# One attention and expert block on one core: gate sides stored one by one, and another order of the setup on every engine

## The chip, the cores and the metric

One core of a Trainium2 chip runs the whole kernel. The time is that of one execution on the device, in microseconds. Three runs of the kernel before took 1215.5, 1217.54 and 1218.06 us; the median is 1217.54.

## The reference, cut to what matters

8192 tokens of 128 features (128 sequences of 64) go through cross attention with 16 heads and then through a mixture of eight experts and a shared one. What the setup prepares is the part that does not depend on the tile: the folded weights, and the gates that come from the boxes.

```
emb = box_relational_embedding(boxes)          # sin and cos of 100 * pos, for every pair of boxes
g = relu(einsum('bnmd,hd->bhnm', emb, Wg) + bg)
q = layernorm(x) @ Wq.T + bq ; k = ctx @ Wk.T + bk ; v = ctx @ Wv.T + bv
a = q k^T / sqrt(64)                           # by head
mn = softmax(log(clip(g, 1e-6)) + a)
x = x + (mn v) @ Wo.T + bo
x = x + experts(layernorm(x))                  # two of eight, and the shared one
```

pos holds log ratios of distances and of box sizes. The sine and cosine of a difference of log sizes is a sum of products of a part of the query box and a part of the key box: those key parts, weighted by the gate weights, are the "gate sides" below.

## The kernel before

The attention goes over 64 tiles of 128 tokens (two sequences each), t, with u = t % 2 and i = t // 2 as buffer and round. `run_pairs` (L64) writes out the first four and last tiles and loops over the rest. All five engines have an instruction stream of their own, written by hand; they wait for each other by semaphores, and each runs strictly in the order of its text. SP issues all loads and stores of this stage.

**The gate sides.** There are five rows f in each of three arrays `side[k]` (L139), each of 4 x 320 bf16 a partition. Row 4 holds the bias. Rows 0 to 3 hold a key side f, in three parts so that bf16 products come near f32: side[0] and side[1] hold the same high half, side[2] the rest. The last 64 of each 320 columns hold the query waves (high, low, high). A side is made in five steps:
- `weigh(f)` on GpSimd (L276): first product `pa`, waits until side f - 1 is summed
- the second product `pb` on VectorE (L379), waits for the same
- the sum or difference `kf` on VectorE (L387, L389)
- `side_high(f)` on ScalarE (L585): two copies to bf16 from `kf`, which it reads with a stride of four elements, into side[0] and side[1]
- `side_low(f)` on VectorE (L391): `kf` less side[0], into side[2], after the first of the two copies

When all are there, SP stores the three arrays to device memory, 1600 KB each (L243), waits for all of it (L246), and only then enters its loop, in which it loads for each tile its rows of the gate sides in four pieces (L252), x again for the residual (L256), and x and ctx of the tile after next (L204, L205). The two arrays side[0] and side[1] lie where x2 of the attention goes, so the first `add_out` (L427) waits for the stores as well.

**Distances.** For each pair of tiles j: `differences` (GpSimd, L269) of key centres that SP loads (`load_keys`, L198), `squares` and `logs` (ScalarE), `clip` and `fractions` (VectorE), `waves` (ScalarE), then `feature_turn` (TensorE, L667).

**Tokens.** VectorE takes the moments of x (L396, L402); `norm_x` (GpSimd, L283) makes 1/sqrt(variance), x normed, and its high and low half; SP turns these halves with a transposing transfer (`turn_x`, L207). `split_ctx` (L301) does the halves of ctx.

**Weights.** `amap` (query and key weights) is split by a copy on ScalarE (L618) and a subtraction on VectorE (L495). Eight copies spread the value bias (L483); TensorE folds the value and output weights with it (L658, L664) into `yb` and `maps`; VectorE makes `ybias` (L506) and the low half of `bmap` (L508).

TensorE then does `map_keys(0)`, four groups into a ring of three banks, emptied by `keys_out` (VectorE, L407), and enters the loop: scores, feature turn and probabilities turned of the tile before, keys of the tile after, gates, outputs, values. On VectorE, the body takes the row maxima of the scores (L517), then waits for x of tile t + 2 (L400), before it goes on with the scores.

The setup's order is the plain text of each block: SP L215 to L246, GpSimd L323 to L343, VectorE L434 to L511, ScalarE L606 to L627, TensorE L655 to L769. The line that ends it on SP:

```
for k in range(3):
    sp.dma_start(qk[:, 5 * k:5 * (k + 1)].rearrange("b r g n -> b (r g n)"), side[k].rearrange("p f g n -> p (f g n)")).then_inc(qk_st, 16)
sp.wait_ge(dif_s, 2)
load_keys(2)
sp.wait_ge(qk_st, 48)
```

Of the kernel before, what the change touches and what calls it, by code (L numbers as in the profile page):

```python
# [20 lines left out]
ACT = mybir.ActivationFunctionType  # L21
X = mybir.AxisListType.X

P = 128
# [3 lines left out]
HP = H // 2  # L28
NB = 4
# [61 lines left out]
def attention_block(nc, w, d, ktab, qk, T):  # L91
# [31 lines left out]
    TAIL = 3  # L123
    with ExitStack() as c:
# [69 lines left out]
        def _(sp):  # L194
# [7 lines left out]

            def load_inputs(t, u):
                sp.dma_start(xt[:, u, :], d["x"][at(t, P), :]).then_inc(x_ld[u], 16)  # L204
                sp.dma_start(ct[:, u, :], d["ctxT"][:, at(t, P)]).then_inc(c_ld[u], 16)  # L205
# [26 lines left out]
            sp.dma_start(kron[:, :], d["kron"]).then_inc(cld, 16)  # L232
            sp.wait_ge(dif_s, 1)
            load_keys(1)
            for t in range(2):
                turn_x(t, t)
            sp.wait_ge(part_s, 5)
            sp.wait_ge(bias_s, 8)
            sp.wait_ge(one_s, 3)
            sp.wait_ge(khi_s, 8)  # L240
            sp.wait_ge(klo_s, 4)
            for k in range(3):
                sp.dma_start(qk[:, 5 * k:5 * (k + 1)].rearrange("b r g n -> b (r g n)"), side[k].rearrange("p f g n -> p (f g n)")).then_inc(qk_st, 16)  # L243
            sp.wait_ge(dif_s, 2)
            load_keys(2)
            sp.wait_ge(qk_st, 48)  # L246
# [21 lines left out]
        def _(pool):  # L268
# [14 lines left out]
            def norm_x(t, u, i):  # L283
# [4 lines left out]
                pool.tensor_tensor(rs[:, u, :], var[:, u, :], w["minus_half"][:, :], ALU.pow).then_inc(rstd, 1)  # L288
                pool.wait_ge(rstd, 2 * t + 2)
# [36 lines left out]
            for k in range(3):  # L326
                pool.memset(side[k][:, 4, :, 256:320], 1.0).then_inc(one_s, 1)
            pool.wait_ge(wave_s, 2)
            pool.wait_ge(gld, 16)
            weigh(0)  # L330
            differences(0)
            weigh(1)
# [4 lines left out]
            weigh(2)  # L337
            weigh(3)
            for t in range(2):
                norm_x(t, t, 0)  # L340
                split_ctx(t, t, 0)
# [3 lines left out]
            def body(t, u, i, first, last):  # L345
                if u == 0 and exists(i + 2):
                    differences(i + 2)
                if not beyond(t + 2 if isinstance(t, int) else t):
                    norm_x(t + 2, u, i + 1)
# [8 lines left out]
        def _(dve):  # L358
# [16 lines left out]
            def gate_side(f):  # L375
                c, s = f // 2, f % 2
                if f:
                    dve.wait_ge(key_s, f)
                dve.tensor_tensor(pb[:, :, :], wave[:, c, s:s + 1, :].to_broadcast([P, H, S]),  # L379
                                  gw[:, 6 + c, :].unsqueeze(2).to_broadcast([P, H, S]), ALU.mult).then_inc(second_s, 1)  # L380
                if f >= 2:
# [45 lines left out]
            def add_out(t, u):  # L427
                dve.wait_ge(y_s, t + 1)
                dve.wait_ge(xb_s, t + 1)
                if early(t, 1):  # L430
                    dve.wait_ge(qk_st, 48)
# [45 lines left out]

            dve.wait_ge(wave_s, 2)
            gate_side(0)
            dve.wait_ge(qld, 16)  # L480
            clip(0)
            for j in range(HP):
                dve.tensor_copy(bvs[:, j, :], bcols[:, 2, j:j + 1].to_broadcast([P, P])).then_inc(spread, 1)  # L483
# [4 lines left out]
            side_low(0)  # L488
            gate_side(1)
# [3 lines left out]
            fractions(0)  # L493
# [3 lines left out]
            gate_side(2)  # L497
            for t in range(2):
                tile_stats(t, t, 0)
                mean_of(t, t)  # L500
            side_low(2)
            gate_side(3)
            side_low(3)
            dve.wait_ge(cld, 32)
            dve.wait_ge(folded, 1)
            dve.tensor_tensor(ybias[:, :], yb, bob[:, :], ALU.add).then_inc(ydone, 1)  # L506
            dve.wait_ge(high, 2)
            dve.tensor_tensor(bmap[:, 1, :], maps, bmap[:, 0, :], ALU.subtract).then_inc(low, 1)  # L508
            clip(1)
            keys_out(0)  # L510
# [54 lines left out]
        def _(act):  # L565
# [19 lines left out]
            def side_high(f):  # L585
                act.wait_ge(key_s, f + 1)
                for k in range(2):
                    act.activation(side[k][:, f, :, 0:256], kf[:, f % 2].rearrange("p h (m g) -> p g (h m)", g=NB), ACT.Copy).then_inc(khi_s, 1)
# [24 lines left out]
            act.activation(wave[:, :, 1, :], babs[:, :, :], ACT.Sin, bias=w["quarter"][:, 0:1], scale=-SIN_SCALE).then_inc(wave_s, 1)  # L613
            side_high(0)
# [1072 lines left out]
```

## Time and profile before

| | |
|---|---|
| median of three runs | 1217.54 us |
| the profiled execution | 1218.23 us |
| its span | 1216.5 us |
| TensorE, matmuls | busy 1058.7 us, 87% |
| VectorE | busy 972.3 us, 80% |
| ScalarE | busy 808.3 us, 66% |
| GpSimd | busy 695.3 us, 57% |
| transfers | 84.33 MB, mean 69 GB/s |

The profile calls TensorE's matmuls PE and its weight loads PEld, VectorE DVE, ScalarE ACT, GpSimd POOL, SyncE SP; a q behind the name is the engine's queue of issued transfers. The shares are averages over stages that differ: the setup takes the first 5 to 6% of the span, the attention up to about 60%, and the routing, the experts and the combination the rest. An instruction's duration can hold time in which it had begun but could not go on.

### The profile page before, as it was taken

What the parts mean: (1) busy time and instruction counts of PE and PEld (TensorE: products, weight loads), DVE (VectorE), ACT (ScalarE), POOL (GpSimd) and SP (SyncE); (2) the same over time, 40 slices, a digit from 0 to 9 for tenths busy, and PEclk for the clock granted to TensorE, in tenths of its full rate; (3) what the DMA queues carried; (4) which work ended last, traced back from release to release, by engine and by line L of the source; (5) the groups of instructions that cost most, each with busy time, mean ns of one, the idle gap of its engine ahead of it and who ended that gap; (6) DMA issues with size and microseconds to landing.
All of it is one profiled execution on the core that took longest, in us unless ns stands there. A gap on an engine that the chain in (4) does not pass through costs nothing. (4 is left out here: it accounts for less than half of the span.)

```text
span 1216.5 us, 49800 instructions
## 1 busy us (share of the span) xinstructions
PE 1058.7 (87%) x17892; PEld 854.0 (70%) x17911; DVE 972.3 (80%) x1802; ACT 808.3 (66%) x1434; POOL 695.3 (57%) x963
## 2 busy tenths in 40 slices
PE   2269999999999999999999994667787999999768
PEld 1248888887878888888878773555565888898723
DVE  6758988888888889888888876847587678888637
ACT  4547777777777777777777755667765555555456
POOL 3436565555555565655555541777774577777700
PEclk9679999999999999999999997569799999999979
DMA  3332111111111111111111104643231444444367
GB/s 111 125 88 43 39 40 37 39 39 38 42 34 42 38 42 36 40 37 39 39 39 41 33 20 138 145 96 69 75 88 34 72 96 91 93 92 93 54 181 234
DMA packets 181335, 84.33 MB, mean 69 GB/s; under 512 B 110350, under 2 KB 174865, under 8 KB 180884
## 3 DMA queue, kind: packets, MB, share of 16 engines
q1 hardware_dynamic: 172564, 66.59, 23.0%
q0 software_dynamic: 8704, 16.87, 4.8%
q8 instruction: 40, 0.66, 0.2%
q14 instruction: 27, 0.22, 0.1%
HBM read 38.33 MB, written 28.26 MB: 55 GB/s over the span
## 5 line engine op out<-in xcount | busy, mean ns | idle before, releaser
L314 POOL TENSOR_TENSOR logits<-logits,inverse_sums 128x512 f32<-128x512 f32 x128 | 136.2, 1085 | 163.2 <-DVE inverse_sums L544 163.2
L604 ACT ACTIVATE mapped_values<-ring_psum 128x512 f32<-128x512 f32 x256 | 152.8, 597 | 105.2 <-PE ring_psum L706 95.5
L880 POOL DMA_INDIRECT results_dram<-e_y,e_numbers x144 | 158.4, 1100 | 70.4 <-issue 42.6
L896 ACT ACTIVATE e_hidden<-e_up_psum,up_biases 128x256 f32<-128x256 f32 x288 | 112.8, 474 | 98.8 <-PE e_up_psum L925 94.1
L706 PE MATMUL ring_psum<-value_map_parts,ctxT_parts 128*64 128x512 bf16 x1536 | 178.0, 381 | 0.0
L411 DVE TENSOR_TENSOR keys_and_queries<-ring_psum,bias_cols 128x512 f32<-128x512 f32 x256 | 164.8, 682 | 2.8 <-PE ring_psum L692 0.8
L1076 POOL DMA_INDIRECT slots_dram<-m_rows,rows_to_fill x128 | 133.1, 1040 | 51.8 <-issue 37.2
L706 PEld LDWEIGHTS ring_psum<-value_map_parts,ctxT_parts 128*64 128x64 bf16 x1536 | 89.4, 111 | 64.8 <-issue 1.8
L517 DVE TENSOR_REDUCE row_maximum<-scores_and_gates_psum 128x8 f32<-128x512 f32 x128 | 82.5, 686 | 57.9 <-PE scores_and_gates_psum L720 57.9
L759 PE MATMUL out_psum<-mapped_values,probs_turned_sb 128*64 128x128 f32 x2048 | 125.9, 276 | 0.7 <-ACT probs_turned_sb L599 0.7
L759 PEld LDWEIGHTS out_psum<-mapped_values,probs_turned_sb 128*64 128x64 f32 x2048 | 110.5, 137 | 11.7 <-issue 10.8
L937 PE MATMUL e_down_psum<-expert_parts,e_hidden_parts 128*128 x1728 | 108.2, 219 | 1.6 <-DVE e_y L854 1.6
L937 PEld LDWEIGHTS e_down_psum<-expert_parts,e_hidden_parts 128*128 128x128 bf16 x1728 | 102.2, 98 | 3.9 <-issue 2.2
L690 PE MATMUL ring_psum<-xT_parts,key_query_weight_parts 128*128 128x128 bf16 x512 | 90.7, 221 | 13.8 <-DVE keys_and_queries L411 13.8
L923 PE MATMUL e_up_psum<-e_T,expert_parts 128*128 128x256 bf16 x288 | 79.8, 277 | 15.3 <-DMA e_T<-slots_dram 9.7
L690 PE MATMUL ring_psum<-ctxT_parts,key_query_weight_parts 128*128 128x128 bf16 x512 | 90.5, 221 | 2.6
L691 PE MATMUL ring_psum<-xT_parts,key_query_weight_parts 128*128 128x128 bf16 x512 | 90.6, 221 | 0.0
L692 PE MATMUL ring_psum<-xT_parts,key_query_weight_parts 128*128 128x128 bf16 x512 | 90.6, 221 | 0.0
L691 PE MATMUL ring_psum<-ctxT_parts,key_query_weight_parts 128*128 128x128 bf16 x512 | 90.2, 220 | 0.0
L867 DVE TENSOR_TENSOR e_hidden_parts<-e_hidden,e_hidden_parts 128x1024 bf16<-128x1024 f32 x72 | 88.2, 1225 | 2.5
L692 PE MATMUL ring_psum<-ctxT_parts,key_query_weight_parts 128*128 128x128 bf16 x512 | 90.2, 220 | 0.0
L538 DVE SCALAR_TENSOR_TENSOR logits<-scores_and_gates_psum,logits 128x1024 f32<-128x1024 f32 x64 | 78.3, 1224 | 9.0 <-PE scores_and_gates_psum L737 5.5
(220 smaller groups left out, 2893.0 us busy)
## 6 DMA issues: line engine op xcount, KB each, us to landing
c_results<-results_dram SPq DMA_DIRECT2D x16, 512.0 KB, 4.0
gate_sides_tile<-gate_sides_dram SPq DMA_DIRECT2D x256, 18.8 KB, 1.7
x_tile<-in_x SPq DMA_DIRECT2D x64, 64.0 KB
ctxT_tile<-in_ctxT SPq DMA_DIRECT2D x64, 64.0 KB, 1.9
key_centres<-key_table_dram SPq DMA_DIRECT2D x64, 64.0 KB, 3.9
x_again<-in_x SPq DMA_DIRECT2D x64, 64.0 KB, 1.8
out<-c_out SPq DMA_DIRECT2D x16, 256.0 KB, 3.5
gate_sides_dram<-x_sb SPq DMA_DIRECT2D x2, 1600.0 KB, 9.1
```

The lines of the kernel that those rows point to most:

```text
L314: pool.tensor_tensor(z[:, u, heads, :], z[:, u, heads, :], inv[:, u, heads].unsqueeze(2).to_broadcast([P, HP, S]), ALU.mult).then_inc(p_s, 1)
L411: dve.tensor_tensor(kp[:, heads, :], ring[(n + 2) % 3][:, :, :], biases[:, heads].unsqueeze(2).to_broadcast([P, HK, P]), ALU.add).then_inc ...
L604: act.activation(vp[:, n // 2, n % 2 * K4:(n % 2 + 1) * K4, :], ring[n % 3][:, :, :], ACT.Copy).then_inc(ve_s, 1)
L690: pe.matmul(out, amap[:, 0, cols], of[:, u, 0, :], start=True, stop=False)
L691: pe.matmul(out, amap[:, 0, cols], of[:, u, 1, :], start=False, stop=False)
L692: mm = pe.matmul(out, amap[:, 1, cols], of[:, u, 0, :], start=False, stop=True)
L706: mm = pe.matmul(out, cT[:, u, cpart, toks], bmap[:, bpart, e * HP * P + n % 2 * BANK:e * HP * P + (n % 2 + 1) * BANK], start=(k == 0), st ...
L759: mm = pe.matmul(AO[toks, :], pT[:, j, toks], vp[:, b, j, :], start=(j == 0), stop=(j == HP - 1))
L880: pool.indirect_dma_start(results, bass.IndirectOffsetOnAxis(idn[:, q, k:k + 1], 0), y[:, q, k, :], None, bounds_check=2 * T * P - 1, oob_ ...
L896: ins = act.activation(hid[:, u, j, :], ph[:, u, j, :], ACT.Gelu, bias=w["up_bias"][:, bass.ds(e, 1), j:j + 1].rearrange("p e j -> p (e j)"))
L937: mm = pe.matmul(pd[:, k, 0:P], hidp[:, q % 4, n, j, toks], weights, start=(j == 0 and n == 0 and weights is hi), stop=(j == FB - 1 and we ...
L1076: pool.indirect_dma_start(slots, bass.IndirectOffsetOnAxis(dest[:, k, c * Q + q:c * Q + q + 1], 0), row[:, c % R, q, k, :], None).then_inc ...
```

## The change

- SP stores each gate side f by three transfers of its own (row f of each array, 320 KB each) as soon as its copies and its low part are there, 15 transfers in all for 3. The wait before the loop is for 240 counts instead of 48. The bias row (4) goes out between sides 1 and 2. The turning of x of tile 0 stands between the stores of sides 0 and 1, that of tile 1 between those of sides 2 and 3; before, both stood ahead of all stores.
- ScalarE makes the second high half from the first, in bf16 and in one run, behind a wait for the first.
- GpSimd takes over the eight copies that spread the value bias. `norm_x` is cut in two, with `inverse_deviation` its first part; the tokens of tile 0 come before `weigh(2)`, `differences(0)` after `weigh(1)`, the three bias copies after `weigh(2)`.
- VectorE: the moments of tile 0 come before the waves; `second_product` is cut from `gate_side` and comes right after the side before is summed; the casts of the waves and their copies come before the first sum; `clip(0)`, `fractions(0)` and `keys_out(0)` are moved later or ahead of `clip(1)` as shown.
- ScalarE: the copy of the key and query weights comes first, side 1 before the squares and logs of pair 0, `waves(0)` after the copy of the value map.
- TensorE: `map_keys(0)` before `feature_turn(0)`.

Nothing else of the kernel differs. The diff, with the indentation cut by eight:

```diff
--- before.py
+++ after.py
@@ -121,6 +121,7 @@
...
     TAIL = 3
+    STORED = 3 * 5 * 16
@@ -200,6 +201,15 @@
...
+    def store_rows(f):
+        for k in range(3):
+            sp.dma_start(qk[:, 5 * k + f].rearrange("b g n -> b (g n)"), side[k][:, f].rearrange("p g n -> p (g n)")).then_inc(qk_st, 16)
+
+    def store_side(f):
+        sp.wait_ge(khi_s, 2 * f + 2)
+        sp.wait_ge(klo_s, f + 1)
+        store_rows(f)
+
@@ -230,20 +240,21 @@
...
     sp.dma_start(kron[:, :], d["kron"]).then_inc(cld, 16)
+    sp.wait_ge(part_s, 5)
+    store_side(0)
...
     load_keys(1)
-    for t in range(2):
-        turn_x(t, t)
-    sp.wait_ge(part_s, 5)
+    turn_x(0, 0)
+    store_side(1)
...
     sp.wait_ge(one_s, 3)
-    sp.wait_ge(khi_s, 8)
-    sp.wait_ge(klo_s, 4)
-    for k in range(3):
-        sp.dma_start(qk[:, 5 * k:5 * (k + 1)].rearrange("b r g n -> b (r g n)"), side[k].rearrange("p f g n -> p (f g n)")).then_inc(qk_st, 16)
+    store_rows(4)
+    store_side(2)
+    turn_x(1, 1)
+    store_side(3)
...
     load_keys(2)
-    sp.wait_ge(qk_st, 48)
+    sp.wait_ge(qk_st, STORED)
@@ -280,12 +291,14 @@
...
-    def norm_x(t, u, i):
+    def inverse_deviation(t, u):
...
         pool.tensor_tensor(rs[:, u, :], var[:, u, :], w["minus_half"][:, :], ALU.pow).then_inc(rstd, 1)
+
+    def norm_x(t, u, i):
@@ -325,20 +338,26 @@
...
         pool.memset(side[k][:, 4, :, 256:320], 1.0).then_inc(one_s, 1)
+    pool.wait_ge(qld, 16)
+    for j in range(HP):
+        pool.tensor_copy(bvs[:, j, :], bcols[:, 2, j:j + 1].to_broadcast([P, P])).then_inc(spread, 1)
...
     weigh(0)
+    inverse_deviation(0, 0)
+    weigh(1)
     differences(0)
-    weigh(1)
+    norm_x(0, 0, 0)
+    split_ctx(0, 0, 0)
+    weigh(2)
...
                          bpart[:, k, :].unsqueeze(1).unsqueeze(3).to_broadcast([P, NB, H, 16])).then_inc(bias_s, 1)
-    weigh(2)
     weigh(3)
-    for t in range(2):
-        norm_x(t, t, 0)
-        split_ctx(t, t, 0)
+    inverse_deviation(1, 1)
+    norm_x(1, 1, 0)
+    split_ctx(1, 1, 0)
@@ -346,6 +365,7 @@
...
         if not beyond(t + 2 if isinstance(t, int) else t):
+            inverse_deviation(t + 2, u)
@@ -372,12 +392,15 @@
...
-    def gate_side(f):
+    def second_product(f):
...
                           gw[:, 6 + c, :].unsqueeze(2).to_broadcast([P, H, S]), ALU.mult).then_inc(second_s, 1)
+
+    def gate_side(f):
+        s = f % 2
@@ -428,7 +451,7 @@
...
         if early(t, 1):
-            dve.wait_ge(qk_st, 48)
+            dve.wait_ge(qk_st, STORED)
@@ -475,39 +498,41 @@
...
+    tile_stats(0, 0, 0)
+    mean_of(0, 0)
     dve.wait_ge(wave_s, 2)
-    gate_side(0)
-    dve.wait_ge(qld, 16)
-    clip(0)
-    for j in range(HP):
-        dve.tensor_copy(bvs[:, j, :], bcols[:, 2, j:j + 1].to_broadcast([P, P])).then_inc(spread, 1)
+    second_product(0)
...
     dve.tensor_tensor(qlo[:, :, :], waves, qhi[:, :, :], ALU.subtract).then_inc(part_s, 1)
-    side_low(0)
-    gate_side(1)
...
         dve.tensor_copy(side[k][:, 0:4, :, 256:320], part[:, :, :].unsqueeze(2).to_broadcast([P, 4, NB, S])).then_inc(part_s, 1)
-    fractions(0)
+    gate_side(0)
+    second_product(1)
+    side_low(0)
+    gate_side(1)
+    second_product(2)
+    tile_stats(1, 1, 0)
+    mean_of(1, 1)
...
     side_low(1)
-    gate_side(2)
-    for t in range(2):
-        tile_stats(t, t, 0)
-        mean_of(t, t)
-    side_low(2)
-    gate_side(3)
-    side_low(3)
...
     dve.tensor_tensor(ybias[:, :], yb, bob[:, :], ALU.add).then_inc(ydone, 1)
+    clip(0)
+    gate_side(2)
+    second_product(3)
+    fractions(0)
+    side_low(2)
+    gate_side(3)
...
     dve.tensor_tensor(bmap[:, 1, :], maps, bmap[:, 0, :], ALU.subtract).then_inc(low, 1)
+    side_low(3)
+    keys_out(0)
     clip(1)
-    keys_out(0)
@@ -584,8 +609,9 @@
...
         act.wait_ge(key_s, f + 1)
-        for k in range(2):
-            act.activation(side[k][:, f, :, 0:256], kf[:, f % 2].rearrange("p h (m g) -> p g (h m)", g=NB), ACT.Copy).then_inc(khi_s, 1)
+        act.activation(side[0][:, f, :, 0:256], kf[:, f % 2].rearrange("p h (m g) -> p g (h m)", g=NB), ACT.Copy).then_inc(khi_s, 1)
+        act.wait_ge(khi_s, 2 * f + 1)
+        act.activation(side[1][:, f, :, 0:256], side[0][:, f, :, 0:256], ACT.Copy).then_inc(khi_s, 1)
@@ -611,16 +637,16 @@
...
     act.activation(wave[:, :, 1, :], babs[:, :, :], ACT.Sin, bias=w["quarter"][:, 0:1], scale=-SIN_SCALE).then_inc(wave_s, 1)
+    act.wait_ge(kld, 32)
+    act.activation(amap[:, 0, :], wkq, ACT.Copy).then_inc(high, 1)
     side_high(0)
+    side_high(1)
...
     logs(0)
-    act.wait_ge(kld, 32)
-    act.activation(amap[:, 0, :], wkq, ACT.Copy).then_inc(high, 1)
-    side_high(1)
-    waves(0)
...
     act.activation(bmap[:, 0, :], maps, ACT.Copy).then_inc(high, 1)
+    waves(0)
@@ -764,8 +790,8 @@
...
     pe.wait_ge(cld, 32)
+    map_keys(0, 0, 0, True)
     feature_turn(0, 0, 0)
-    map_keys(0, 0, 0, True)
...
     def body(t, u, i, first, last):
```

## Rows read from the trace of the kernel before

**Rows 1.** Windows of 10 us: busy us by engine, granted clock, transfer share, GB/s.
```profile
core 0: us, PE busy (x) PEld busy (x) DVE busy (x) ACT busy (x) POOL busy (x), PEclk, DMA share, GB/s
...
60.00:70.00 10.00, 0.00 (x0) 0.00 (x0) 0.00 (x0) 0.00 (x0) 0.61 (x1) 0.54 0.55 187
70.00:80.00 10.00, 7.59 (x136) 4.70 (x140) 7.09 (x12) 6.16 (x10) 4.59 (x8) 0.61 0.30 69
```

**Rows 2.** Timeline of SP's queue: start us, us, engine, line, transfer.
```profile
51.18 0.90 SPq L243 DMA_DIRECT2D gate_sides_dram<-x_sb  x2
52.12 1.21 SPq L243 DMA_DIRECT2D gate_sides_dram<-gate_sides_third  x1
...
66.18 1.71 SPq L252 DMA_DIRECT2D gate_sides_tile<-gate_sides_dram  x4
...
68.43 0.38 SPq L204 DMA_DIRECT2D x_tile<-in_x  x1
...
77.13 1.21 SPq L213 DMA_TRANSPOSE xT_parts<-x_parts  x1
```

**Rows 3.** Waits up to 75 us of SP and VectorE: total us, times, longest.
```profile
SPq L71 <- POOL x_parts L299: 30.7, 2, 27.2
...
DVE bn L400 <- DMA x_tile<-in_x: 13.0, 1, 13.0
```

**Rows 4.** A window of 40 us of the attention's loop, columns as in rows 1.
```profile
400.00:440.00 40.00, 39.83 (x846) 32.07 (x842) 35.76 (x57) 29.70 (x47) 22.68 (x40) 1.00 0.17 40
```

**Rows 5.** VectorE's timeline in the setup; idle time before, with releaser, in brackets.
```profile
9.06 1.23 DVE L379 TENSOR_TENSOR second_product<-waves,gate_weight_rows 128x1024 f32<-128x1024 f32 x1 [0.83 <-ACT waves L613]
...
17.66 0.79 DVE L361 TENSOR_TENSOR distances<-distances,least_distances 128x256 f32<-128x256 f32 x1 [4.35 <-ACT distances L568]
18.37 3.69 DVE L483 COPY value_bias_spread_sb<-bias_cols 128x128 f32<-128x128 f32 x8
...
27.32 2.13 DVE L492 COPY x_sb<-query_low 128x1024 bf16<-128x1024 bf16 x1
29.37 0.41 DVE L492 COPY gate_sides_third<-query_high 128x1024 bf16<-128x1024 bf16 x1
...
46.15 1.96 DVE L393 TENSOR_TENSOR gate_sides_third<-key_side,x_sb 128x1024 bf16<-128x1024 f32 x1 [2.08 <-ACT x_sb L588]
...
48.23 2.27 DVE L508 TENSOR_TENSOR value_map_parts<-scores_and_gates_psum,value_map_parts 128x2048 bf16<-128x2048 f32 x1
51.51 0.42 DVE L361 TENSOR_TENSOR distances<-distances,least_distances 128x256 f32<-128x256 f32 x1 [1.01 <-ACT distances L568]
51.85 2.05 DVE L411 TENSOR_TENSOR keys_and_queries<-ring_psum,bias_cols 128x512 f32<-128x512 f32 x3
...
70.28 0.29 DVE L400 BATCH_NORM_STATS2 bn<-x_tile 128x6 f32<-128x128 f32 x1 [12.98 <-DMA x_tile<-in_x]
```

**Rows 6.** GpSimd's timeline in the setup and in the first tiles.
```profile
9.12 2.93 POOL L280 TENSOR_TENSOR first_product<-waves,gate_weight_rows 128x1024 f32<-128x1024 f32 x1 [7.32 <-ACT waves L613]
...
16.26 1.90 POOL L280 TENSOR_TENSOR first_product<-waves,gate_weight_rows 128x1024 f32<-128x1024 f32 x1
18.11 2.21 POOL L335 COPY x_sb<-bias_parts 128x1024 bf16<-128x1024 bf16 x2
...
39.74 2.19 POOL L288 TENSOR_TENSOR rstd<-var_eps,minus_half 128x1 f32<-128x1 f32 x1
...
49.66 0.29 POOL L306 CAST ctxT_parts<-ctxT_tile 128x128 bf16<-128x128 f32 x1
...
73.10 0.81 POOL L293 TENSOR_SCALAR x_norm<-x_tile,mean_var,rstd 128x128 f32<-128x128 f32 x1 [0.24 <-POOL rstd L288]
```

**Rows 7.** ScalarE's timeline.
```profile
44.11 3.91 ACT L588 ACTIVATE x_sb<-key_side 128x1024 bf16<-128x1024 f32 x2 [0.91 <-DVE key_side L389]
...
71.73 1.06 ACT L637 ACTIVATE logits<-logits 128x1024 f32<-128x1024 f32 x1 [13.39 <-DVE logits L523]
```

**Rows 8.** Windows of 2 us after the stores have landed.
```profile
66.00:68.00 2.00, 0.00 (x0) 0.00 (x0) 0.00 (x0) 0.00 (x0) 0.43 (x1) 0.50 0.21 39
68.00:70.00 2.00, 0.00 (x0) 0.00 (x0) 0.00 (x0) 0.00 (x0) 0.18 (x1) 0.50 0.35 88
```

## The prediction

> **What bounds the kernel now.** I read first the windows by stage, because the change touches only the setup. Once the loop over the tiles runs, the tensor engine is busy 39.83 of 40 us [rows 4]: nothing can be gained there, and work that enters the loop earlier leaves it earlier by the same amount. The setup is the opposite: from 60 to 70 us TensorE, VectorE and ScalarE do nothing at all, and it is full again only in the following window [rows 1]. Then the timeline of SP's queue says what they wait for. The three stores of the gate sides are issued at 51.18, 51.6 and 52.12 us, and the first load of a gate tile, behind the wait for all of them, at 66.18; the x tile of the third tile is queued behind that, at 68.43 [rows 2]. The waits agree: VectorE sits 13.0 us on that x tile, and SP sat 30.7 us on the x parts, of which 27.2 for the first tile, ahead of the stores in its queue [rows 3]. VectorE resumes at 70.28 [rows 5]. So the path to the loop is: four gate sides are built one after the other, the last low part ends at 46.15 + 1.96 = 48.11 [rows 5], the x parts of tile 1 hold SP until 51.18, the stores take 51.18 to 66.1, and 4.1 us later VectorE starts on the loop. TensorE's clock stands at its low level of 1.2 GHz (granted 0.54 and 0.61) around this hole [rows 1]; it does so after any idle stretch of some us, before and after, so I put no gain on it.
>
> **The stores.** 14.9 us now, from the first issue to the landing of the last, for 3 x 1600 KB. Afterwards five groups of three go out, 320 KB each; four of them leave while the next sides are computed, and only the last (983 KB in all) stands on the path. Taking 1.85 us as the fixed part (x tile, issued at 68.43, VectorE released at 70.28 [rows 2, 5]), the rest scales by five: (14.9 - 1.85)/5 + 1.85 = 4.5 us. Bounds: 14.9/5 = 3.0 and 3.0 + 1.85 = 4.85. The twelve more issues cost SP 12 x 0.43 = 5.2 us (0.90 for two [rows 2]), of which nine fall before side 2 is ready and the last three are in the 4.5.
>
> **The build-up of the sides.** Its prices: a product or sum of 1024 elements on VectorE 1.23, a low part 1.96, the two weight subtractions 2.27 each, small ones 0.42 or less, a keys_out piece 0.68 [rows 5]; a weigh on GpSimd 1.90, a bias copy 1.1, the longest step of norm_x 0.81, the others and those of split_ctx about 0.3 to 0.4 [rows 6]; a high part on ScalarE 1.96 (two took 3.91) [rows 7]. Now VectorE loses time to its own order: it waits 4.35 us for the squares before clip(0), then gives 3.69 us to the value-bias copies before it takes up side 1 [rows 5].
>
> The second high half now reads the bf16 first half in one run instead of the strided key side: between 1.06 (1024 elements in one run [rows 7]) and 1.96; I take 1.06, as it is that access. It starts behind the first (no cost on VectorE, whose low part waits for the first alone), and so frees ScalarE 0.9 us a side.
>
> **VectorE and GpSimd against each other.** A weigh started at 9.12 beside VectorE's product of 9.06 takes 2.93 instead of 1.90 [rows 5, 6]; a clip beside a weigh takes 0.79 where it takes 0.42 alone, and a bf16 copy beside a weigh 2.13 where it takes 0.41 [rows 5]; a step on a single column of GpSimd takes 2.19 us beside a low part [rows 6]. The two take turns. I replay the new order with this: a long instruction of one holds the other's, small ones slip in between. The Trainium skill (SBUF — State Buffer, Who interferes with whom) states it as an exclusive lock for the whole instruction, for copies in the two-port modes and for a tensor_tensor with two SBUF inputs against GpSimd's reads. By that, the bias copies would hold VectorE too, which is the second rival.
>
> **The replay** (us from the span's start, both engines' orders read off the diff). The waves are there at 9.04 [rows 5]. The value-bias copies move to GpSimd, ahead of its first weigh, about from 5 to 7.5 us: eight of 128x128, 0.29 each by the cast of that size [rows 6], hidden in its idle time before 9.12 (7.32 us in its row). Without that cover they would cost 2.3. But they run beside VectorE's short box instructions, which lead to the waves: 0 to 2 us, I take 0.5, added at the end. The moments of tile 0 fit before 9.04.
> - Product 0 to 10.3; weigh 0 to 12.05; the casts of the waves are held by it, and with three copies end at 13.8; sum 0 to 15.0, against 13.3 now. Here the new order costs 1.7.
> - High half 0 to 17.0. Product 1 holds weigh 1, which ends at 18.1; low 0 then 18.1 to 20.0; differences(0) takes GpSimd to 20.6 and holds sum 1 to 21.8. Store 0 leaves at 20.
> - Product 2 to 23.1, moments of tile 1, low half of the key weights 23.9 to 26.1, low 1 to 28.1 (store 1). Meanwhile GpSimd gets its five steps of norm_x and split_ctx of tile 0 in between, to 28.5; weigh 2, now queued behind them, ends at 30.5. Out bias and clip(0) hide there.
> - Sum 2 to 31.8, product 3 to 33.0. Bias copies to 33.6 (store of row 4), weigh 3 to 35.6 with the fractions around it to 36.3; low 2 to 38.2 (store 2); sum 3 to 39.3; low half of the value map 39.2 to 41.4, under which ScalarE makes high half 3 to 41.3; low 3 to 43.4.
> - With the 0.5: 43.9, where it is 48.11 now.
>
> What else might be later: x parts of tile 1 (turn_x(1) stands before the last store) are ready about 41.1 and their transpose takes 1.21 to issue [rows 2], so SP is free at 42.4, 1.0 us before low 3. If that cover went, each us on GpSimd's norm_x(1) would cost one. khi of side 3 comes at 42.4 with the second copy at 1.06, at 43.3 with 1.96: nothing in both. differences(1) may hold load_keys(2) to 45, which delays only the issue of the gate loads, behind the landing anyway. map_keys(0) is freed from the features and from the low side part; its fourth piece waits for keys_out(0), now behind low 3: 43.9 + 4 x 0.7 + some 1.5 of matmuls, then clip, fractions and row maxima: about 50. VectorE would wait for the x tile until 52.5 (below), so 2.5 us of cover. In the loop inverse_deviation directly precedes norm_x: nothing changes.
>
> **The sum.** Stored at 43.9 + 4.5 = 48.4 instead of 66.1; the 4.1 us to VectorE's start follow as now: 52.5 instead of 70.28. Gain 17.7. The profiled execution took 1218.23 us (span 1216.5), 0.69 above the median of the three, 1217.54. 1218.23 - 17.7 = 1200.5; against the median 1199.8.
>
> **The rivals.**
> - *No turns taken* (the engines only wait for semaphores). The casts then end at 12.1, sum 0 at 13.3, low 1 at 24.3, low 2 at 30.5, sum 3 at 31.7, low 3 at 37.5, stored at 42.0 with 4.5 and 40.5 with 3.0: gains 24.1 to 25.6, 1193.4 or 1191.9. Against it stand the four stretched rows.
> - *Turns in full*: the bias copies (1.1 each) also alternate with VectorE. Sum 2 goes to 32.8, product 3 to 35.0, weigh 3 to 38.3, low 2 to 41, low 3 to 46.3, with 0.5 46.8; stored 51.3: gain 14.8, 1202.7. With the full 2 us at the head, 4.85 for the store and 1 us for small steps that do hold: 1205.6. For it: the rule cited; the first value-bias copy, which alone makes up a good part of the 3.69 us beside the bias copies [rows 5, 6]. Against: the seven others ran beside the later bias copies.
> - *The smaller pieces are slow.* The rows are 2560 B instead of 12800 B. At the 88 GB/s of the window in which gate and x tiles are loaded [rows 8], the last side takes 11 us: gain 11.2, 1206.3.
> - *Slower than before.* The same mechanism decides from 983 KB/22.2 us = 44 GB/s down: then the last store lands after 66.1. At 39 GB/s, the rate of the neighbouring window of gate loads [rows 8], it takes 25.2 us, lands at 69.1, and the kernel comes to 1220.5. Against it: those windows hold few bytes in flight, a store here has 128 pieces over all partitions.
> - *The sooner start gives nothing*: it is lost again in the loop, on key centres or a gate tile that are not there yet. Within 0.2%, 1217.5. With TensorE at 39.83 of 40 us [rows 4] there is no slack in which it could vanish.
>
> **How the numbers follow.** Forecast 0.47; turns in full 0.25; no turns 0.18; slow pieces but still faster 0.05; lost in the loop 0.03; slower 0.02. What a measurement can tell from no change is 0.2%, 2.4 us. Faster 0.95, same 0.03, slower 0.02. The range takes in the first three and the middle of the fourth: 1192.5 to 1206.5, about 9 in 10 of the chance by these cases, one of which I keep for errors of the replay.
>
> **What would show it.** In the changed profile: five groups of stores, the last issued near 44 us and landed 4 to 5 us later; low 3 ending near 43.9; two high halves of about 2.0 and 1.1; the three casts of the waves stretched beside weigh 0; the gate-tile load near 48.4 and VectorE's bn_stats of the third tile near 52.5, after which all engines repeat the old loop 17.7 us sooner. The forecast is wrong if low 3 comes at 47 (turns in full) or 38 (none), if SP's last group of stores leaves well after low 3 (turn_x(1) has become the wait), if VectorE waits at 50 for something other than the x tile, or if a first matmul of the loop shifts by another amount than the whole kernel.

## The result, and the profile after

The changed kernel takes 1203.34 us, the median of four runs (1201.39 to 1205.45), against 1217.24 for the kernel before, also of four. The ratio is 0.9891, with a 95% interval of 0.987 to 0.9912: 13.9 us faster. Run again beside other kernels it took 1201.58 against 1215.91, a ratio of 0.9884 (0.9868 to 0.9901). The profiled execution was the slowest of its four: 1205.45 us, with a span of 1203.7.

First SP's queue, as in [rows 2] (start us, us, engine, line, transfer), from the profile of the changed kernel:

```profile
19.88 0.82 SPq L206 DMA_DIRECT2D gate_sides_dram<-x_sb  x2
...
39.20 0.81 SPq L206 DMA_DIRECT2D gate_sides_dram<-x_sb  x2
40.06 0.46 SPq L206 DMA_DIRECT2D gate_sides_dram<-gate_sides_third  x1
41.94 1.17 SPq L223 DMA_TRANSPOSE xT_parts<-x_parts  x1
44.41 0.81 SPq L206 DMA_DIRECT2D gate_sides_dram<-x_sb  x2
45.27 0.46 SPq L206 DMA_DIRECT2D gate_sides_dram<-gate_sides_third  x1
45.78 1.51 SPq L201 DMA_DIRECT2D key_centres<-key_table_dram  x2
48.32 1.71 SPq L263 DMA_DIRECT2D gate_sides_tile<-gate_sides_dram  x4
...
50.58 0.38 SPq L214 DMA_DIRECT2D x_tile<-in_x  x1
```

The stores of side 0 leave at 19.88. Those of side 2 are issued at 39.20 and the last group at 44.41, where the kernel before issued all three stores at 51.18. The first gate tile is loaded at 48.32 (it was 66.18): the last group has landed 3.9 us after its first issue, where the three big stores took 14.9. The turning of x of tile 1 ends at 41.94 + 1.17 = 43.1, ahead of the group behind it. The x tile of the third tile is issued at 50.58 (68.43).

VectorE's timeline, for [rows 5]:

```profile
9.14 1.23 DVE L399 TENSOR_TENSOR second_product<-waves,gate_weight_rows 128x1024 f32<-128x1024 f32 x1 [0.20 <-ACT waves L639]
10.28 1.99 DVE L506 CAST query_high<-waves 128x256 bf16<-128x256 f32 x1
...
13.78 1.22 DVE L410 TENSOR_TENSOR key_side<-first_product,second_product 128x1024 f32<-128x1024 f32 x1
...
29.88 1.86 DVE L410 TENSOR_TENSOR key_side<-first_product,second_product 128x1024 f32<-128x1024 f32 x1 [1.96 <-POOL first_product L291]
31.77 1.94 DVE L399 TENSOR_TENSOR second_product<-waves,gate_weight_rows 128x1024 f32<-128x1024 f32 x1
33.64 1.25 DVE L389 SCALAR_TENSOR_TENSOR turns<-distances,turn_offsets 128x256 f32<-128x256 f32 x1
...
42.38 1.96 DVE L416 TENSOR_TENSOR gate_sides_third<-key_side,x_sb 128x1024 bf16<-128x1024 f32 x1
...
54.29 0.29 DVE L423 BATCH_NORM_STATS2 bn<-x_tile 128x6 f32<-128x128 f32 x1 [3.89 <-DMA x_tile<-in_x]
```

The first product starts at 9.14, 0.08 later than before. The cast of the waves takes 1.99 us beside the first weigh; sum 0 ends at 15.0. The last low part ends at 44.34 (48.11). VectorE goes on at 54.29 (70.28), but that is 3.7 us after the x tile's issue, where it was 1.85 before.

GpSimd's timeline, for [rows 6], and then ScalarE's, for [rows 7]:

```profile
4.99 2.29 POOL L343 COPY value_bias_spread_sb<-bias_cols 128x128 f32<-128x128 f32 x8 [3.18 <-DMA bias_cols<-in_bias_cols]
...
27.59 2.09 POOL L291 TENSOR_TENSOR first_product<-waves,gate_weight_rows 128x1024 f32<-128x1024 f32 x1
29.63 3.01 POOL L355 COPY x_sb<-bias_parts 128x1024 bf16<-128x1024 bf16 x2
...
34.58 2.07 POOL L291 TENSOR_TENSOR first_product<-waves,gate_weight_rows 128x1024 f32<-128x1024 f32 x1
```

```profile
40.30 2.04 ACT L612 ACTIVATE x_sb<-key_side 128x1024 bf16<-128x1024 f32 x1 [0.46 <-DVE key_side L412]
42.36 1.06 ACT L614 ACTIVATE x_sb<-x_sb 128x1024 bf16<-128x1024 bf16 x1
```

The eight value-bias copies take 2.29 us in GpSimd's idle time. The first two bias copies take 3.01 us where [rows 6] have 2.21. The second weigh shown, weigh 3, starts at 34.58. The second high half takes 1.06 us, the first 2.04.

Two windows, with the columns of [rows 1, 4]: busy us of TensorE's matmuls and weight loads, VectorE, ScalarE and GpSimd, the granted clock, the transfers' share, GB/s:

```profile
60.00:70.00 10.00, 10.00 (x208) 7.89 (x206) 8.52 (x16) 7.77 (x11) 5.58 (x10) 0.93 0.16 39
...
400.00:440.00 40.00, 39.82 (x847) 32.00 (x848) 35.68 (x58) 30.30 (x47) 23.60 (x41) 1.00 0.16 40
```

From 60 to 70 us, where three engines did nothing, TensorE is now busy for all 10.00. In the loop nothing has changed: 39.82 of 40 us, where [rows 4] have 39.83.

TensorE starts again at its lower clock in both kernels: the granted clock is 0.50 from 70 to 75 us before and from 55 to 60 us now, and it is 1.00 from 80 us before and from 65 us now. So it neither gives nor takes in the difference.

The time that was won can be followed through the trace. The scores of the second tile start at 62.95 instead of 79.09, 16.1 us sooner. At the routing, VectorE takes the reciprocal of the variances at 767.84 instead of 783.90, still 16.1 sooner, and the first expert result is at 935.90 instead of 952.17, 16.3 sooner. But the results are read back only 12.6 us sooner (1150.29 instead of 1162.91), and the span ends 12.8 us sooner. Between the first expert result and the read-back this execution lost 3.6 us.

### The profile page after: what moved, and what is told of

Read it like the earlier page. It is cut to its first block and busy times, and to the rows that moved or that the text cites. A ratio compares the mean times of both kernels' runs of the same rounds, so it can differ in the third digit from the quotient of the medians.

```text
span 1203.7 us, 49814 instructions
## 1 busy us (share of the span) xinstructions
PE 1060.2 (88%) x17892; PEld 855.4 (71%) x17911; DVE 977.2 (81%) x1794; ACT 805.6 (67%) x1434; POOL 709.4 (59%) x971
```

## The experiments

Each states its place in the setup by three times: the end of low 3, the first gate load, and VectorE's moments of the third tile (changed kernel: 44.34, 48.32, 54.29). These repeat to some tenths of a microsecond, while whole runs of one kernel lie up to 5.3 us apart.

**1. Both kernels once more**, without an edit.

> The changed kernel once more, unaltered, to see what repeats. In its first trace every instruction up to the routing runs 16.1 us earlier than before, and the last results are read only 12.6 us earlier: 3.5 us were lost among the experts. If that loss belongs to this execution alone (theory), the shift at the routing is again 16.0 to 16.2 us, while the shift at the end differs by a us or more from 12.8, and the median over more rounds comes to 14 to 16 us below the kernel before. If the earlier start itself costs the experts something (rival), the end again lies 12.5 to 13.5 us earlier.

Measured: 1201.58 us (1200.87 to 1203.6). The three times are 44.46, 48.46 and 54.66; the reciprocal of the variances is at 767.52, the first expert result at 935.66, the read-back at 1145.89 and the span 1199.8. From first expert result to read-back it took 210.2 us here, 214.4 in the first execution, and between 209.5 and 211.4 in every other trace of this study; the first trace of the kernel before has 210.7. So the loss of 3.6 us belonged to one execution.

> The kernel before, unaltered, for a second trace. Its first profiled execution took 1218.23 us, up to 3.5 above other runs. Theory: the setup repeats to 0.3 us (first gate load at 66.2, third tile's moments at 70.3) and what varies from one execution to the next lies among the experts, after the routing. Rival: the stores' landing varies by 1 us or more, and with it the gain.

Measured: 1217.31 us; first gate load at 66.19 and moments at 70.31, where the first trace has 66.18 and 70.28. The setup repeats, and the end of the stores with it. The spans of the two second executions, 1215.6 and 1199.8, lie 15.8 us apart.

**2. The stores together again**, all else as changed.

```diff
-    STORED = 3 * 5 * 16
+    STORED = 3 * 16
...
-    sp.wait_ge(part_s, 5)
-    store_side(0)
...
     turn_x(0, 0)
-    store_side(1)
+    turn_x(1, 1)
+    sp.wait_ge(part_s, 5)
     sp.wait_ge(bias_s, 8)
     sp.wait_ge(one_s, 3)
-    store_rows(4)
-    store_side(2)
-    turn_x(1, 1)
-    store_side(3)
+    sp.wait_ge(khi_s, 8)
+    sp.wait_ge(klo_s, 4)
+    for k in range(3):
+        sp.dma_start(qk[:, 5 * k:5 * (k + 1)].rearrange("b r g n -> b (r g n)"), side[k].rearrange("p f g n -> p (f g n)")).then_inc(qk_st, 16)
```

> The changed kernel with the three stores of 1600 KB at the place of the last group, all else as changed. If the path runs over the stores (theory), the low part of side 3 still ends at 44.3 us, the first gate tile is loaded at 44.4 + 14.9 = 59.3 instead of 48.3, VectorE takes the moments of the third tile at 63.4 instead of 54.3, and the time is 9 us above the changed kernel, about 1212. If small pieces cost about what they save (rival), it is at most 3 us above.

Measured: 1210.22 us (1208.31 to 1212.23), ratio to the kernel before 0.9953 (0.9935 to 0.9971). SP's queue:

```profile
44.58 0.84 SPq L253 DMA_DIRECT2D gate_sides_dram<-x_sb  x2
45.46 0.92 SPq L253 DMA_DIRECT2D gate_sides_dram<-gate_sides_third  x1
...
59.47 1.71 SPq L262 DMA_DIRECT2D gate_sides_tile<-gate_sides_dram  x4
```

Low 3 ends at 44.48 and the first store is issued at 44.58; the gate tile is loaded at 59.47, 14.9 us later, as before the change, and the moments are at 63.61. These times met the expectation to 0.2 us, and the whole time is 8.6 us above the 1201.58 of the changed kernel beside it. The path runs over the stores. What is left, 5.7 us against the kernel before, is the order's share. Its stores leave 6.6 us sooner (44.58 for 51.18), and only 3.6 of these are the sides being ready sooner (44.48 for 48.11). The other 3.0 are the turning of x of tile 1: it held SP until 51.0 in the kernel before, and ends at 43.25 here, ahead of low 3.

**3. The stores split, and nothing else** (the kernel before with `store_side` and `store_rows`, both turnings of x ahead of the last group).

```diff
+    sp.wait_ge(part_s, 5)
+    store_side(0)
+    store_side(1)
+    sp.wait_ge(bias_s, 8)
+    sp.wait_ge(one_s, 3)
+    store_rows(4)
+    store_side(2)
     for t in range(2):
         turn_x(t, t)
-    sp.wait_ge(part_s, 5)
-    sp.wait_ge(bias_s, 8)
-    sp.wait_ge(one_s, 3)
-    sp.wait_ge(khi_s, 8)
-    sp.wait_ge(klo_s, 4)
-    for k in range(3):
-        sp.dma_start(qk[:, 5 * k:5 * (k + 1)].rearrange("b r g n -> b (r g n)"), side[k].rearrange("p f g n -> p (f g n)")).then_inc(qk_st, 16)
+    store_side(3)
```

> The kernel before with the stores alone split by side (row 4 between sides 1 and 2), and every other order as it was, both turnings of x ahead of the last group. Theory: the last group leaves at 51.2 us, when the x parts of tile 1 are turned, and lands at 55.2 to 55.7; the gate tile is loaded 10.5 to 11 us earlier than before, and the time is 8.5 to 10.5 us below before, about 1208, two thirds of the whole gain. Rival: the order brings most of it, and this one gives under 6 us.

Measured: 1206.89 us (1204.86 to 1208.43), ratio 0.9926 (0.9908 to 0.9944): 9.0 us below before.

```profile
43.96 6.16 SPq L223 DMA_TRANSPOSE xT_parts<-x_parts  x2
50.22 1.00 SPq L206 DMA_DIRECT2D gate_sides_dram<-x_sb  x2
...
55.91 1.72 SPq L263 DMA_DIRECT2D gate_sides_tile<-gate_sides_dram  x4
```

The last group leaves at 50.22 behind the second turning of x and the gate tile is loaded at 55.91, 10.3 us sooner than before, just short of the 10.5 expected. Two things in this trace are not the edit's. The first key centres are loaded at 9.75 instead of 10.74, with the same program up to there, and all of the setup follows about 0.9 us sooner (low 3 ends at 47.23 instead of 48.11). And the last group takes 5.7 us to land instead of 3.9, of which more in 7. The two parts alone, 9.0 and 5.7, make 14.7; together they measured 14.3. That they add up fits one path on which they stand one behind the other, but each of these medians is known only to about 2 us.

**4. The second high half from the key side.**

```diff
-    act.activation(side[1][:, f, :, 0:256], side[0][:, f, :, 0:256], ACT.Copy)
+    act.activation(side[1][:, f, :, 0:256], kf[:, f % 2].rearrange("p h (m g) -> p g (h m)", g=NB), ACT.Copy)
```

> The changed kernel with the second high half made from the strided key side again. Theory: the second copies take 2.0 instead of 1.06 us, side 3's ends at 44.2, still ahead of its low part at 44.3, so the first gate tile is loaded at 48.3 as now, within 0.3 us. Rival: ScalarE's 0.9 us a side adds up along the chain of sides, and it comes 1 to 3.8 us later.

Measured: 1203.64 us in a single run; the two copies of side 3 end at 44.36, low 3 ends at 44.47, the gate tile is loaded at 48.47 and the moments are at 54.44, all equal to the changed kernel's second trace to 0.2 us. The faster copy is worth nothing here, as it ends before the low part in either form (at 43.42 and at 44.36).

**5. The bias copies on ScalarE.**

```diff
     act.activation(amap[:, 0, :], wkq, ACT.Copy).then_inc(high, 1)
+    act.wait_ge(bias_s, 5)
+    for k in range(3):
+        act.activation(side[k][:, 4, :, 0:256].rearrange("p g (h m) -> p g h m", h=H),
+                       bpart[:, k, :].unsqueeze(1).unsqueeze(3).to_broadcast([P, NB, H, 16]), ACT.Copy).then_inc(bias_s, 1)
...
     weigh(2)
-    pool.wait_ge(bias_s, 5)
-    for k in range(3):
-        pool.tensor_copy(side[k][:, 4, :, 0:256].rearrange("p g (h m) -> p g h m", h=H),
-                         bpart[:, k, :].unsqueeze(1).unsqueeze(3).to_broadcast([P, NB, H, 16])).then_inc(bias_s, 1)
     weigh(3)
```

> The changed kernel with the three copies of the bias row made by ScalarE, between its copy of the key weights (ends at 11.1) and the first high half (15.0), where it is idle. Theory: on GpSimd they took turns with VectorE's sum 2, product 3 and fractions (1.86, 1.94 and 1.25 us instead of 1.22, 1.23 and 0.42) and kept weigh 3 back; without them low 3 ends 2 to 2.5 us sooner, at 41.9 to 42.4, and the gate tile is loaded at 46. Rival: sum 2 waits for weigh 2 anyway and the chain is bound by the weighs; then low 3 moves by under 1 us.

Measured: 1200.37 us (1196.8 to 1202.06) against 1216.62, ratio 0.9866 (0.9846 to 0.9887). VectorE, and at the end GpSimd's weigh 3:

```profile
29.92 1.23 DVE L406 TENSOR_TENSOR key_side<-first_product,second_product 128x1024 f32<-128x1024 f32 x1 [1.96 <-POOL first_product L291]
31.18 1.23 DVE L395 TENSOR_TENSOR second_product<-waves,gate_weight_rows 128x1024 f32<-128x1024 f32 x1
32.33 2.12 DVE L385 SCALAR_TENSOR_TENSOR turns<-distances,turn_offsets 128x256 f32<-128x256 f32 x1
...
40.47 1.98 DVE L412 TENSOR_TENSOR gate_sides_third<-key_side,x_sb 128x1024 bf16<-128x1024 f32 x1
...
31.23 2.94 POOL L291 TENSOR_TENSOR first_product<-waves,gate_weight_rows 128x1024 f32<-128x1024 f32 x1 [1.50 <-DVE key_side L406]
```

Sum 2 and product 3 take 1.23 us each, where the changed kernel has 1.86 and 1.94. The first fraction step, 1.25 there, is the one that now meets weigh 3, and takes 2.12. Weigh 3 starts at 31.23 instead of 34.58. Low 3 ends at 42.45, 2.0 us sooner than in the changed kernel's second trace. So the bias copies on GpSimd did hold VectorE, and the engines take turns over them too.

**6. Weigh 2 sooner**, on top of 5.

```diff
     differences(0)
+    weigh(2)
     norm_x(0, 0, 0)
     split_ctx(0, 0, 0)
-    weigh(2)
```

> As bias_on_act, and weigh 2 ahead of norm_x and split_ctx of tile 0 on GpSimd. Theory: VectorE's wait of 1.96 us for weigh 2 goes, but weigh 2 now holds back the low half of the key weights on VectorE by 1.3 us; low 3 ends at 40.5 to 41.5, another 1 us sooner than with the bias moved alone. Rival: the turns only change place, and it ends no sooner than in bias_on_act.

Measured: 1199.35 us (1198.16 to 1200.75), ratio 0.9857 (0.9837 to 0.9878). Low 3 ends at 41.67, 0.8 us sooner than in 5 and just past the 41.5 expected. The wait for weigh 2 is gone, but the low half of the key weights now takes 3.46 us beside it instead of 2.36, and low 2 takes 3.61 instead of 1.95 beside weigh 3. Most of the wait has become stretched instructions.

**7. The x tile's landing.** In the changed kernel the x tile lands 1.9 us late. Two suspects: the key centres, issued just ahead, and something outside the kernel's own transfers. Four kernels move the centres.

`keys_later`: load_keys(2) behind the first tile's loads.

```diff
-    sp.wait_ge(dif_s, 2)
-    load_keys(2)
     sp.wait_ge(qk_st, STORED)
...
         load_inputs(t + 2, u)
+    if early(t, 1):
+        sp.wait_ge(dif_s, 2)
+        load_keys(2)
```

> The changed kernel with load_keys(2) issued behind the first tile's loads instead of ahead of the wait for the stores. In the changed kernel the x tile lands 3.7 to 3.9 us after its issue; before, and with the stores together, 1.9. Theory: the key centres' many small pieces, still in flight behind the last stores, delay it; then here it lands after 1.9 us and VectorE goes on at 52.4 to 52.8 instead of 54.3 to 54.7, 1.5 to 2 us sooner. Rival: it is something else that falls into those us, as an instruction fetch of 16 KB in one piece; then it still lands after 3.5 us or more.

Measured: 1203.1 us in a single run; gate load at 48.54, moments at 53.57. The issue of the x tile, and then GpSimd:

```profile
51.64 0.38 SPq L214 DMA_DIRECT2D x_tile<-in_x  x1
...
57.66 0.61 POOL L286 TENSOR_TENSOR distances<-key_centres,centres 128x256 f32<-128x256 f32 x1 [12.62 <-DMA key_centres<-key_table_dram]
```

VectorE went on at 53.57: the x tile landed after 1.93 us, as the theory says. But it was issued 0.9 us later, since the four gate loads took 2.56 us to issue instead of 1.72. Then GpSimd waits for the centres until 57.66, with norm_x of the third tile behind them, and the third tile's scores are at 73.05, against 72.82 in the changed kernel's second trace. No gain.

`keys_sooner`: on top of 6, differences(1) ahead of norm_x(1), load_keys(2) ahead of the last group of stores, turn_x(1) behind it.

```diff
     weigh(3)
+    differences(1)
     inverse_deviation(1, 1)
     norm_x(1, 1, 0)
     split_ctx(1, 1, 0)
-    differences(1)
...
-    turn_x(1, 1)
-    store_side(3)
     sp.wait_ge(dif_s, 2)
     load_keys(2)
+    store_side(3)
+    turn_x(1, 1)
```

> As weigh_sooner, and differences(1) on GpSimd directly behind weigh 3, so that SP can issue load_keys(2) ahead of the last group of stores; turn_x(1) behind that group. keys_later showed that the x tile lands 1.9 us after its issue once the key centres are out of its way, but there GpSimd then waited for the centres until 57.7 and the gain was gone at the next tile. Theory: with the centres both ahead of the stores and in time, the third tile's moments come 4.1 us after the first gate load instead of 6.0, at 49.8 instead of 51.7, and the 1.9 us last into the loop: about 1197.5. Rival: the 1.9 us are hidden by something else, and the third tile's scores are no sooner than in weigh_sooner, 70.1.

Measured: 1199.04 us, ratio 0.9854 (0.9833 to 0.9875). The x tile lands 1.97 us after its issue, but the last group of stores takes 7.5 us to land (42.11 to 49.61), and the moments come at 53.84, 2.2 us later than in 6. The theory failed, and the third tile's scores, at 72.60, come 2.5 us later than in 6, where the rival had them at the same place. This group has the centres' small pieces just ahead of it: it moves under 100 GB/s for its first 2.5 us, where the group of 6 is at 389 GB/s within 0.9 us. That is 1.6 of the 3.6 us by which it is late.

`high_parts_first`: on top of that, the high parts of side 3 stored before its low part.

```diff
-    store_side(3)
+    sp.wait_ge(khi_s, 8)
+    store_rows(3, (0, 1))
+    sp.wait_ge(klo_s, 4)
+    store_rows(3, (2,))
```

> As keys_sooner, and of side 3 the two high parts are stored when ScalarE is done with them, the low part alone when VectorE is. Theory: 320 KB are left for the end instead of 983; they land about 3 us after low 3 instead of 4, the gate tile is loaded 1 us sooner, about 1196.5. Rival: SP or the landing of the pieces is bound by a fixed time, and it gains under 0.4 us.

Measured: 1198.81 us, ratio 0.985 (0.9832 to 0.9868). The gate load is at 47.96 instead of 49.61 and the moments at 52.45 instead of 53.84. Of the 1.7 us, nothing shows in the time against keys_sooner.

`keys_apart`: on top of 6, a second buffer for the centres of pair 2, loaded 20 us ahead of the last stores, with a semaphore of its own (the choice of buffer in load_keys and differences is left out here).

```diff
+    third_keys = sb("key_centres_third", [P, 4, S])
     load_keys(1)
+    load_keys(2)
...
-    sp.wait_ge(dif_s, 2)
-    load_keys(2)
```

> As weigh_sooner, with a second buffer for the key centres of pair 2, loaded directly behind those of pair 1, some 20 us before the last stores: in keys_sooner they were issued just ahead of the last group, which then landed after 7.5 us instead of 3.9. Theory: the centres' small pieces cost whatever stands behind them in the queue 2 to 3 us, stores or tiles; out of both, the gate tile is loaded at 45.6 and VectorE goes on 4.1 us later, at 49.7 instead of 51.7, and the routing is reached at 762.6 instead of 764.55; about 1197.5. Rival: the x tile's 1.9 us are not the centres' and it goes on at 51.5 again.

Measured: 1197.72 us (1195.16 to 1200.48), ratio 0.9832 (0.9816 to 0.9849). SP's queue, and VectorE's moments:

```profile
42.22 0.81 SPq L208 DMA_DIRECT2D gate_sides_dram<-x_sb  x2
43.08 0.43 SPq L208 DMA_DIRECT2D gate_sides_dram<-gate_sides_third  x1
47.98 1.70 SPq L264 DMA_DIRECT2D gate_sides_tile<-gate_sides_dram  x4
...
50.21 0.38 SPq L216 DMA_DIRECT2D x_tile<-in_x  x1
...
52.20 0.29 DVE L426 BATCH_NORM_STATS2 bn<-x_tile 128x6 f32<-128x128 f32 x1 [3.69 <-DMA x_tile<-in_x]
```

Here the key centres can't be the cause. They are nowhere near, and still the group of 42.22 lands only at 47.98, after 5.8 us instead of 3.9; the x tile then takes 2.0 us. The moments are at 52.20, not at 49.7.

`keys_apart_parts`: on top of that, the high parts of side 3 first, by the edit of high_parts_first.

> As keys_apart, and of side 3 the high parts are stored ahead of the low part. Theory: with 320 KB behind the low part instead of 983 the gate tile is loaded 0.8 to 1 us sooner still. Rival: the landing of a single store is 3 us in any case and turn_x(1) ahead of it holds SP; under 0.4 us.

Measured: 1198.01 us, ratio 0.9838 (0.982 to 0.9856). The gate load is at 45.39 and the moments at 50.72: 2.6 and 1.5 us sooner than in keys_apart, with no difference shown in the time.

What all these traces share is one row of the transfer queues, an instruction fetch of 16 KB in a single packet. This is it in the changed kernel, in the window 51 to 52 us (packets, MB, share of the 16 engines' time):

```profile
q8 instruction: 1, 0.02, 6.5%
```

It falls between the x tile's issue at 50.58 and its landing. In keys_apart it lies in the window 44 to 45, in the middle of the late stores:

```profile
q1 hardware_dynamic: 163, 0.37, 96.1%
q8 instruction: 1, 0.02, 8.0%
```

From 46 to 47 us the rest of these stores, q1, is down to this:

```profile
q1 hardware_dynamic: 10, 0.02, 6.2%
```

Of sixteen engines' time 6.2% is 1.0 us, what a single engine can give, and from 47 to 48 it is six packets more. All the others had gone by 46, and the gate tile waited for these. The changed kernel's x tile looks alike: from 52 to 53 us, 26 packets and 7.7%. The fetch itself, 6.5% of 16 engines over 1 us, is 1.0 us on one of them.

The fetch lies in the late stores in keys_sooner (at 46, with 11 packets and 6.4% left from 48 to 49) and in high_parts_first (at 47); at 48 in keys_later and at 45 in keys_apart_parts, where the gate loads' issue is long (2.56 and 2.94 us); at 48 in weigh_sooner and at 49 in bias_on_act, behind an x tile that takes 3.8 and 4.0 us. In the kernel before and in stores_together it comes at 52, under the big stores, and in split_only at 51, in the last group, which there takes 5.7 us; in these three the x tile lands after 1.9 us. Wherever the fetch falls, what is under way or being issued is 1 to 2 us late, but for the big stores, which have a fetch in them in every trace and so can't be compared.

This is a coincidence in place in all these traces, and not an experiment on the fetch, which wasn't tried. It is shown that the centres are not needed for the delay (keys_apart), and that they are not enough for it: in split_only they are issued 5.0 us ahead of the x tile, as in the changed kernel (4.8), and the x tile lands after 1.9 us.

## Why the prediction was right, and where it was off

**The bound: right.** The hole from 60 to 70 us was the last group of stores and the loads behind it. Experiment 2 puts it back by that edit alone, and the 4.1 us from the gate load to VectorE are there again (59.47 to 63.61).

**The stores: right, and mis-sized by 0.6.** Sum 4.5 us, measured 3.9. Subtracting one fixed part and scaling the rest was nearer than scaling alone (3.0). Pieces of 2560 B cost little rate: the last group moves at 379 GB/s from 46 to 47 us, where the big stores of before move at 410 to 435 from 59 to 63. Both rivals, which priced the pieces at 88 and 39 GB/s, fell.

**The replay: the end right, by errors that cancel.** Forecast 43.9 for the end of low 3, measured 44.34. By its steps: sum 0 at 15.0, as said, with the casts held by weigh 0. Low 1 at 27.39 instead of 28.1, and weigh 2 at 29.68 instead of 30.5, as the small steps slipped in better than assumed. Then product 3 ended at 33.71 instead of 33.0 and low 2 at 39.13 instead of 38.2: the step that failed is "Bias copies to 33.6", which priced them at nothing on VectorE. They ended at 34.62. Experiment 5 puts their price at 2.0 us. The 0.5 us at the head, for the value-bias copies beside the short box instructions, was 0.08. Half of the rival "turns in full" was therefore true: its mechanism held for the bias copies, and its sum (46.8) came out 2.5 us too late: 0.8 of that lay in the steps before them, 0.4 in the head, and the other 1.2 or so in turns that it priced too high from sum 2 on. The rule of the Trainium skill cited there (SBUF — State Buffer, Who interferes with whom) agrees with the trace: sum 2 took 1.86 us beside a bias copy and 1.23 without. The row of the value-bias copies (3.69 us for eight beside the bias copies) already spoke for it in part, and I set it aside.

**The cover: right.** The x parts of tile 1 were ready at 41.84 and not at 41.1, but low 3 was later too: SP was free 1.2 us before low 3 (forecast 1.0), side 3's second high half came at 43.42, 0.9 before low 3, and the row maxima were done at 50.4 (about 50), 3.9 us before the x tile. The second copy brought nothing, as experiment 4 shows.

**From the gate load to VectorE: wrong by 1.9.** "The 4.1 us to VectorE's start follow as now" took 6.0. The x tile's 1.85 us from issue to landing became 3.7. The sum took the 4.1 us as a property of the loads, and they depend on what else the transfer engines do at that moment. By the traces of 7 that is the instruction fetch, which lay under the long stores before; this is argued from its place and not shown by an edit.

**The clock: no gain, as said, but by a rule that is too wide.** "After any idle stretch of some us" does not hold at the start: in the kernel before, TensorE has no matmul in the first 20 us, and the granted clock is 1.00. It is 0.50 only from 35 us, after TensorE has worked and stopped again.

**The time.** The trace shows 16.1 us at the loop and at the routing, where 17.7 were forecast; the difference is nearly all the 1.9 just named. The medians differ by 13.9 and 14.3, with intervals that reach 15.8 and 16.1. 3.6 us of the first profiled execution were its own, among the experts; the kernel before showed 1218.23 and 1217.31 in its profiled executions and medians of 1215.91 to 1217.24 without. The second executions, 15.8 us apart in span, agree with the traces. What makes the other 2 us between traces and medians is open: no stage of any trace shows it. 1203.34 lies 3.5 above the forecast of 1199.8 and inside the range.

**A version that beats both.** keys_apart, which has the bias copies on ScalarE, weigh 2 first and the third centres in a buffer of their own, takes 1197.72 us, 0.9832 (0.9816 to 0.9849) of the kernel before; the changed kernel has 0.9891 and 0.9884 (0.9868 to 0.9901). Between it and weigh_sooner (0.9857) no difference is shown, and by the trace weigh_sooner reaches the routing sooner (764.55 against 766.26).

## What to carry to other kernels

When a big store closes a setup, look at when its parts were ready: splitting it by readiness took 9.0 of 14.3 us here, for twelve more issues of 0.43 us in idle time. Look too at what stands ahead of the store in its queue: taking the turning of x away from there was 3.0 of the 6.6 us that the order won at the stores. When replaying an order by hand, let two engines whose rows show turns, as VectorE and GpSimd here, take them over every long instruction, copies included, or the sum is right only by luck, as 43.9 was here. A stretch behind a long transfer is not a constant: something else may have been hiding under that transfer.

## What the hardware showed that was not expected

- One 16 KB instruction fetch and a delay of 1 to 2 us in the transfers around it went together in all traces but those of the big stores, on stores (5.7 and 5.8 us instead of 3.9) as on a 64 KB tile (3.7 to 4.0 us instead of 1.9). The late part was no more than one of the sixteen engines can carry (10 packets and 6.2% of their time in 1 us). keys_sooner's 7.5 us hold the key centres as well.
- A GpSimd step that moves 128 elements a partition took 4.58 us (norm_x of tile 0 in weigh_sooner, from 24.38 to 28.96), where [rows 6] have 0.81: it ended only after two of VectorE's instructions had, the low half of the key weights (to 26.53) and low 1 (to 28.40). A small step can pay for its neighbour's length more than once.
- ScalarE's copy of 1024 elements took 2.04 us reading f32 with a stride of four elements and 1.06 reading bf16 in one run. Its instruction on 1024 f32 elements in one run takes 1.06 as well [rows 7], so the stride is what costs.
